# Attention's head: the first transposition moved ahead of seven pairs of maxima, four pairs caught up inside the first unit

## The chip, the cores and the metric

The kernel runs on one core of one Trainium2 chip. The metric is the device time in microseconds (us); lower is better.

## The reference

A token embedding, one attention block and one mixture of experts. The change lies in the attention, of which this is the core (4 sequences of 2048 tokens, width 256, 16 heads of 16):

```python
h = jnp.take(L0_tok_weight, x, axis=0)
h = h + attn(layernorm(h), ...)
h = h + ffn(layernorm(h), ...)          # router, 32 experts, top 1

def attn(x, ...):
    query = heads(ct_q @ Wu_q_w + Wu_q_b) + heads(rope(ct_q @ Wq_r_w + Wq_r_b))
    key = heads(ct_kv @ Wu_k_w + Wu_k_b) + heads(rope(x @ Wk_r_w + Wk_r_b))
    value = heads(ct_kv @ Wu_v_w + Wu_v_b)
    attn = softmax(einsum('bhqd,bhkd->bhqk', query, key) / scale)
    return einsum('bhqk,bhkd->bhqd', attn, value) ... @ Wo_w + Wo_b
```

The softmax subtracts each row's true maximum over the keys before the exponential.

## The kernel before

Three stages follow one another. The first (phase A) makes queries, keys and values and writes them to DRAM. The second (`phase_b`) is the attention, 8 steps long. The third (phase C) is the output projection, the router and the experts. The change touches `phase_b` alone, and in it only the instructions of the tensor engine (PE).

**Units, groups, pairs.** A step handles 8 units; a unit is 512 queries of 4 heads. Two kinds of work are done on each unit, one unit apart.

- *Maxima.* A unit has 32 *pairs* (`MAX_UNIT`). One pair (`maximum` for h = 1, then h = 0, L848 to L868) is two matmuls of 128 queries against 512 keys, one for the upper and one for the lower 64 rows of the array, into one of two PSUM buffers `ps_m`. The vector engine (DVE) reduces each pair to row maxima (`reduce_max`, L1016). A pair waits (`maxima_ok`) until the pair two before it, whose buffer it takes, has been reduced. After the 32nd pair of a unit DVE takes the maximum over all keys (`neg_max`, L1022), GpSimd (POOL) splits it into three bf16 parts (L810 to L816, `split_ok`), PE transposes these (`turn`, L881), ScalarE (ACT) copies the result (`copy_rows`, L975), and SyncE (SP) issues two DMAs (`max_rows`, L733) that place it as extra rows below the unit's queries.
- *Scores.* With these rows the score matmul (`score`, L897) gives scores with the maximum already subtracted. ACT takes the exponential (L1001), and a weighted sum with the values follows (`weigh`, L914, 8 instructions for half of a group). The first score of a unit waits for the rows (`rows_in`).

A unit's scores go in 16 *groups* of 4 heads against 128 keys. The loop `step_of` (L932) writes PE's order out by hand: each half of a group is score, two maxima (one pair, for a later unit), score, and half a weighted sum that belongs to the group two before (`LAG`). In group 2 of a unit both halves of that sum stand at the end of the group; the very first unit has no sums before that. In group 13 (`TURN`) the next unit's transposition takes the place of a score's bank.

**The head.** `LEAD` is 42: the pairs run 42 ahead of the loop. So before the first score PE issues 42 pairs in one go, waits for the split of unit 0, transposes, waits until the constant ones are in (`ones_in`), and enters the loop, whose first score waits for the rows:

```python
for n in range(-LEAD, 0):
    maximum(0, n, 1)
    maximum(0, n, 0)
...
may_turn(0, 0, None)
turn(0, BANKS - 1)
pe.wait_ge(ones_in, 2 * 2 * 16)
```

Every engine executes its instructions in the order in which they are issued; what stands behind a waiting instruction waits too. Pairs are counted from 1 below: the 35th pair is the one with `n = -LEAD + 34`.

Of the kernel before, what the change touches and what calls it, by code (L numbers as in the profile page):

```python
# [37 lines left out]
QUAD = 4  # L38
# [571 lines left out]
def phase_b(nc, block, sem, dram, stage, first_heads, router, attention):  # L610
# [10 lines left out]
    MAX_UNIT = HP * QT * KC  # L621
    STEPS = QUADS // 2
    LEAD = MAX_UNIT + 10
# [2 lines left out]
    RING = 16  # L626
    SLOTS_PV = RING // QUAD
    TURN = 13

    def places(last):  # L630

        order = []
        for n in range(TILES):
            lu, k, j = n // PER_UNIT, n // QUAD % KT, n % QUAD
            if k == TURN and j == 0 and not (last and lu == UNITS - 1):
                order.append(("turn", lu + 1))
            order.append(("tile", n))
        bank_of, uses_before, turn_before, turn_bank = {}, {}, {}, {}
        used, latest = [0] * BANKS, [None] * BANKS
        for place, (kind, i) in enumerate(order):  # L640
            bank = place % BANKS
            if kind == "turn":
                turn_bank[i] = bank, used[bank]
                latest[bank] = i
            else:
                bank_of[i], uses_before[i], turn_before[i] = bank, used[bank], latest[bank]
                used[bank] += 1
                latest[bank] = None
        return bank_of, uses_before, turn_before, turn_bank, used
# [4 lines left out]
    with ExitStack() as ctx, ExitStack() as within:  # L654
# [192 lines left out]
        def _(pe):  # L847
            def maximum(step, n, h):  # L848

                m = n + LEAD
                lu, g = m // MAX_UNIT, m % MAX_UNIT
                par, qt = (lu // 4) % 2, lu % 4
                p, t, c = g // (QT * KC), g // KC % QT, g % KC
                if h and not (n < 0 and m < 2):
                    pe.wait_ge(maxima_ok[m % 2], step * (MAXIMA // 2) + m // 2)
                if h and g == 0 and qt == 0:

                    if n == -LEAD:
                        pe.wait_ge(early_in, EARLY)  # L860
                    else:
                        pe.wait_ge(stacks_in[par], step * LOADS + (lu // 8 + 1) * LOADS - (0 if par else EARLY))
                if h and n == MAX_UNIT - LEAD:
                    pe.wait_ge(stacks_in[0], LOADS - EARLY)
                rows = slice(BASE * h, BASE * h + SROWS)
                mm = pe.matmul(ps_m[m % 2][:, h, :], queries_r[par][rows, qt, p, t * P:(t + 1) * P],  # L866
                               keys_r[par][rows, p, c * 512:(c + 1) * 512], start=True, stop=True)
                if h == 0:  # L868
                    mm.then_inc(maxima_ps, 1)

            def may_turn(step, lu, uses):

                pe.wait_ge(split_ok, step * UNITS + lu + 1)
                pe.wait_ge(rows_ok, step * UNITS + lu)
                if uses is not None:
                    bank, before = uses
                    pe.wait_ge(probs_ok[bank], step * PER_BANK[bank] + before)

            def turn(lu, bank):

                pe.transpose(ps_s[bank][:].bitcast(BF16)[0:PARTS * QUAD * QT, 0:P], neg_split[:, lu % 2].rearrange("p h r b -> p (h r b)"), ident[:]).then_inc(rows_ps, 1)  # L881

            def score(step, n, at, first):

                lu, k, p, h = n // PER_UNIT, n // QUAD % KT, n % QUAD // 2, n % 2
                par, qt = (lu // 4) % 2, lu % 4
                bank = at[0][n]
                pe.wait_ge(probs_ok[bank], step * PER_BANK[bank] + at[1][n])
                if at[2][n] is not None:
                    pe.wait_ge(rows_ok, step * UNITS + at[2][n] + 1)  # L890
                if first and n == BANKS - 1:
                    pe.wait_ge(rows_ok, 1)
                if n % PER_UNIT == 0:

                    pe.wait_ge(rows_in[lu % 2], step * (UNITS // 2 * ROW_LOADS) + (lu // 2 + 1) * ROW_LOADS)
                rows = slice(BASE * h, BASE * h + MROWS)
                pe.matmul(ps_s[bank][:], keys_r[par][rows, p, k * P:(k + 1) * P],  # L897
                          queries_r[par][rows, qt, p, :], start=True, stop=True).then_inc(scores_ok, 1)

            def weigh(step, n, at, half):  # L900

                lu, k = n // PER_UNIT, n // QUAD % KT
                par = (lu // 4) % 2
                bank = at[0][n + QUAD - 1]
                cols = slice(half * (CH // 2), (half + 1) * (CH // 2))
                if half == 0:
                    pe.wait_ge(probs_ok[bank], step * PER_BANK[bank] + at[1][n + QUAD - 1] + 1)
                if k == 0 and half == 0:

                    pe.wait_ge(weighted_ok, step * UNITS + lu)  # L910
                    if lu % 4 == 0:
                        pe.wait_ge(vals_in[par], step * 32 + 32)
                for j in range(QUAD):
                    mm = pe.matmul(ps_o[32 * j:32 * j + 32, cols], vals[:, par, k, VW * j:VW * (j + 1)],  # L914
                                   probs[:, (n + j) % RING, cols], start=k == 0 and half == 0, stop=k == KT - 1 and half == 1)
                if half:
                    mm.then_inc(pv_ok[n // QUAD % SLOTS_PV], 1)
# [1 line left out]
            pe.wait_ge(stage.trans_copied, NCH)  # L919
            pe.wait_ge(stage.latents_copied, 2 * NCH)  # L920
            pe.wait_ge(stage.values_copied, 2 * NCH)
            for n in range(-LEAD, 0):
                maximum(0, n, 1)
                maximum(0, n, 0)
            pe.wait_ge(ident_ok, 1)
# [1 line left out]
            pe.wait_ge(stage.full_ok[1], 2 * NCH)  # L927
            may_turn(0, 0, None)
            turn(0, BANKS - 1)
            pe.wait_ge(ones_in, 2 * 2 * 16)  # L930

            def step_of(step, first, last):  # L932
                at = PLACES[1 if last else 0]
                for n in range(0, TILES, QUAD):
                    lu, k = n // PER_UNIT, n // QUAD % KT
                    turns = k == TURN and not (last and lu == UNITS - 1)
                    if turns:
                        may_turn(step, lu + 1, at[3][lu + 1])
                    more = not (last and n // 2 + LEAD >= MAXIMA)
                    for half in range(2):  # L940
                        i = n + 2 * half
                        if turns and half == 0:
                            if more:
                                maximum(step, i // 2, 1)
                            turn(lu + 1, at[3][lu + 1][0])
                            score(step, i, at, first)
                        else:
                            score(step, i, at, first)
                            if more:
                                maximum(step, i // 2, 1)  # L950
                        if more:
                            maximum(step, i // 2, 0)
                        score(step, i + 1, at, first)
                        halves = (0, 1) if k == LAG and half else () if k == LAG else (half,)
                        for part in halves:
                            if n >= LAG * QUAD:
                                weigh(step, n - LAG * QUAD, at, part)
                            elif not first:
                                weigh(step - 1, TILES + n - LAG * QUAD, PLACES[0], part)

            step_of(0, True, False)
            for step in range(1, STEPS - 1):
                step_of(step, False, False)
            step_of(STEPS - 1, False, True)
            for n in range(TILES - LAG * QUAD, TILES, QUAD):
                for half in range(2):
# [3 lines left out]
        def _(act):  # L970
            def copy_rows(step, lu, bank):
                act.wait_ge(rows_ps, step * UNITS + lu + 1)

                act.wait_ge(rows_in[lu % 2], step * (UNITS // 2 * ROW_LOADS) + (lu // 2) * ROW_LOADS)
                act.activation(neg_rows[:, lu % 2, :], ps_s[bank][:].bitcast(BF16)[0:PARTS * QUAD * QT, 0:P], ACT.Copy).then_inc(rows_ok, 1)  # L975
# [9 lines left out]
            def step_of(step, first, last):  # L985
                at = PLACES[1 if last else 0]
                for n in range(TILES):
                    lu, k, j = n // PER_UNIT, n // QUAD % KT, n % QUAD
                    bank = at[0][n]
                    if k == TURN and j == 0 and not (last and lu == UNITS - 1):  # L990
                        copy_rows(step, lu + 1, at[3][lu + 1][0])
# [754 lines left out]
```

## Time and profile before

| | us |
|---|---|
| median of 3 runs | 3335.95 (3335.52 to 3338.67) |
| the profiled execution | 3340.24 |
| its span | 3338.3 |
| PE busy | 3216.4 (96%) |
| DVE busy | 2908.5 (87%) |
| ACT busy | 2467.4 (74%) |

All times of the trace are microseconds from the start of the span. Phase A ends, for PE, at about 280; the attention's head runs from there to 334.5, and its loop to about 2940.
### The profile page before, as it was taken

The page shows a single profiled execution, that of the slowest core. Times are in us where ns is not written, and L with a number is a line of the kernel's source. Part 1 is how long each engine was busy: PE and PEld are TensorE (multiplying, and loading weights), DVE is VectorE, ACT ScalarE, POOL GpSimd, SP SyncE. Part 2 cuts the span into 40 slices and gives each one's busy share as a digit, 9 for nine tenths or more (in the row PEclk, how much of TensorE's full clock was granted, in tenths as well). Part 3 has the DMA queues.
Part 4 walks back from the last instruction along what each step waited for, and adds up shares of the span by engine and source line. Part 5 has one row for each costly group of instructions (what it writes and reads, how often), then busy time and mean ns, then how long its engine had stood idle before and what let it go on. Part 6 is the DMA issues. An engine that isn't in the chain of part 4 may idle for free. (4 is left out here: it accounts for less than half of the span.)

```text
span 3338.3 us, 67582 instructions
## 1 busy us (share of the span) xinstructions
PE 3216.4 (96%) x27520; PEld 1382.3 (41%) x27520; DVE 2908.5 (87%) x3157; ACT 2467.4 (74%) x4578; POOL 568.8 (17%) x752
## 2 busy tenths in 40 slices
PE   7997999999999999999999999999999999986998
PEld 3443333333333333333333333333333333375666
DVE  6889999999999999999999999999999999476222
ACT  3331888888888888888888888888888888932221
POOL 7882000000000000000000000000000000056233
PEclk9997999999999999999999999999999999987999
DMA  6894213131313131313131222222122220078663
GB/s 205 254 294 147 55 54 69 40 72 37 72 37 72 40 72 40 71 37 72 41 84 36 72 43 66 51 58 51 58 47 58 48 83 21 31 236 281 219 234 100
DMA packets 250466, 305.40 MB, mean 91 GB/s; under 512 B 45013, under 2 KB 177662, under 8 KB 244780
## 3 DMA queue, kind: packets, MB, share of 16 engines
q1 hardware_dynamic: 238124, 271.63, 29.1%
q0 software_dynamic: 12032, 29.45, 2.6%
q8 instruction: 217, 3.56, 0.5%
q14 instruction: 93, 0.76, 0.1%
HBM read 165.81 MB, written 139.23 MB: 91 GB/s over the span
## 5 line engine op out<-in xcount | busy, mean ns | idle before, releaser
L1016 DVE TENSOR_REDUCE max_parts<-ps_m 128x2 f32<-128x1024 f32 x2048 | 2487.1, 1223 | 86.8 <-PE ps_m L866 75.8
L1001 ACT ACTIVATE probs<-ps_s 128x512 f32<-128x512 f32 x4096 | 2216.4, 597 | 313.4 <-PE ps_s L897 169.7
L866 PE MATMUL ps_m<-keys,queries 48*128 48x512 f32 x4096 | 1489.1, 454 | 18.2 <-DVE max_parts L1016 18.2
L897 PE MATMUL ps_s<-queries,keys 51*128 51x512 f32 x4096 | 1483.1, 447 | 12.7 <-DMA queries<-neg_rows 3.4
L914 PE MATMUL ps_o<-probs,vals 128*32 128x256 f32 x16384 | 1296.1, 391 | 0.0
L897 PEld LDWEIGHTS ps_s<-queries,keys 51*128 51x128 f32 x4096 | 610.5, 185 | 836.6 <-issue 789.9
L866 PEld LDWEIGHTS ps_m<-keys,queries 48*128 48x128 f32 x4096 | 597.2, 187 | 77.7 <-DVE max_parts L1016 51.2
L914 PEld LDWEIGHTS ps_o<-probs,vals 128*32 128x32 f32 x16384 | 330.1, 108 | 722.2 <-issue 704.0
L822 POOL TENSOR_TENSOR heads_out<-weighted,recip_rows 128x512 f32<-128x512 f32 x63 | 80.8, 1283 | 2147.8 <-DMA recip_rows<-recip_rows_dram 2147.8
L1646 DVE TENSOR_TENSOR hidden<-ps_u,silu 128x320 f32<-128x320 f32 x64 | 31.5, 492 | 133.1 <-PE ps_u L1578 133.1
L1622 ACT ACTIVATE silu<-ps_g 128x320 f32<-128x320 f32 x64 | 28.0, 437 | 147.6 <-PE ps_g L1578 147.6
L1551 POOL DMA_INDIRECT out<-result,tokens_d x80 | 77.8, 973 | 179.2 <-DVE result L1652 159.7
L520 ACT ACTIVATE parts<-full 128x1024 fp32r<-128x1024 f32 x32 | 33.8, 1057 | 97.2 <-DVE full L566 72.0
L1652 DVE SCALAR_TENSOR_TENSOR result<-ps_y,rows_d 128x256 f32<-128x256 f32 x80 | 38.7, 484 | 54.7 <-PE ps_y L1589 54.7
L404 POOL TENSOR_TENSOR parts<-full,parts 128x1024 fp32r<-128x1024 f32 x32 | 75.6, 2362 | 36.0 <-ACT parts L520 35.7
L1578 PE MATMUL ps_g<-rows_td,w_gate 128*128 128x320 f32 x256 | 77.7, 448 | 0.5 <-issue 0.5
L1321 ACT ACTIVATE rows_c<-resid,shift_c,rstd_c 128x256 f32<-128x256 f32 x64 | 33.2, 589 | 57.7 <-POOL shift_c L1216 57.7
L1578 PE MATMUL ps_u<-rows_td,w_up 128*128 128x320 f32 x256 | 74.1, 432 | 0.0
L1254 PE MATMUL ps_p<-w_o,att_t 128*128 128x256 f32 x256 | 71.7, 443 | 2.5 <-DVE resid L1349 2.5
L1589 PE MATMUL ps_y<-w_down,hidden 128*64 128x256 f32 x640 | 72.6, 382 | 0.7 <-DVE hidden L1646 0.7
L566 DVE SCALAR_TENSOR_TENSOR full<-ps_r,b_cols,sums 128x512 f32<-128x512 f32 x64 | 45.1, 746 | 31.5 <-POOL sums L396 28.5
L1239 POOL DMA_INDIRECT slot_rows<-rows_c,slot x64 | 63.4, 991 | 20.8 <-issue 15.4
(108 smaller groups left out, 1574.6 us busy)
## 6 DMA issues: line engine op xcount, KB each, us to landing
slot_rows<-empty SPq DMA_DIRECT2D x16, 1290.0 KB, 5.2
rows_d<-slot_rows SPq DMA_DIRECT2D x16, 1290.0 KB, 8.5
vext<-val SPq DMA_DIRECT2D x64, 256.0 KB, 5.2
halves_q<-parts SPq DMA_DIRECT2D x64, 256.0 KB, 3.7
halves_k<-parts SPq DMA_DIRECT2D x64, 256.0 KB, 3.1
keys<-halves_k SPq DMA_DIRECT2D x32, 512.0 KB, 8.1
queries<-halves_q SPq DMA_DIRECT2D x128, 128.0 KB, 3.3
vals<-vext SPq DMA_DIRECT2D x32, 512.0 KB, 5.5
```

The lines of the kernel that those rows point to most:

```text
L404: pool.tensor_tensor(parts[:, k % 2, x, 1].bitcast(F32R), full[:, x], parts[:, k % 2, x, 0], ALU.subtract).then_inc(low_ok[x], 1)
L822: pool.tensor_tensor(heads_out[:, lu % 2, :], weighted[:, lu % 2, :], recip_rows[:, lu % 2, :], ALU.mult).then_inc(heads_ok, 1)
L866: mm = pe.matmul(ps_m[m % 2][:, h, :], queries_r[par][rows, qt, p, t * P:(t + 1) * P], keys_r[par][rows, p, c * 512:(c + 1) * 512], start= ...
L897: pe.matmul(ps_s[bank][:], keys_r[par][rows, p, k * P:(k + 1) * P], queries_r[par][rows, qt, p, :], start=True, stop=True).then_inc(scores ...
L914: mm = pe.matmul(ps_o[32 * j:32 * j + 32, cols], vals[:, par, k, VW * j:VW * (j + 1)], probs[:, (n + j) % RING, cols], start=k == 0 and ha ...
L1001: act.activation(probs[:, n % RING, :], ps_s[bank][:], ACT.Exp, scale=SCALE).then_inc(probs_ok[bank], 1)
L1016: dve.tensor_reduce(max_parts[:, lu % 2, :, p, t, c], ps_m[m % 2][:], AX.X, ALU.max).then_inc(maxima_ok[m % 2], 1)
L1239: pool.indirect_dma_start(dram["slot_rows"], bass.IndirectOffsetOnAxis(ap=slot[:, k, t:t + 1], axis=0), rows[:, k, t, :], None, bounds_che ...
L1254: mm = pe.matmul(ps_p[:, t // 2, t % 2 * DM:(t % 2 + 1) * DM], att_t[:, k, d, t * P:(t + 1) * P], w_o[:, d, :], start=d == 0, stop=d == KD ...
L1551: pool.indirect_dma_start(out, bass.IndirectOffsetOnAxis(ap=tokens[:, k, i:i + 1], axis=0), result[:, k % 2, i, :], None, bounds_check=T - ...
L1578: mm = pe.matmul(bank[m][:, 0:CAP], w[:, k, KD * e + d, m * P:(m + 1) * P], by_half[:, :, e, :], start=d == 0, stop=d == KD - 1)
L1589: mm = pe.matmul(ps_y[n % 2][e * HALF:(e + 1) * HALF, 0:DM], hidden[:, k % 2, e, f, i * HALF:(i + 1) * HALF], w_down[:, k, (FF // P) * e + ...
```

## The change

PE issues the transposition of unit 0's maxima behind the 35th pair instead of the 42nd (`TURN_LEAD` = 35), then three more pairs (36 to 38), and then enters the loop. There the pairs run four behind their former place at first (`behind`); in groups 3, 6, 9 and 11 of the first unit (`CATCH_UP`) one extra pair stands ahead of the group's first score. From group 11 on the order is that of the kernel before. The number of instructions on every engine is the same, and the order on DVE, ACT, POOL and SP is unchanged.

```diff
--- before.py
+++ after.py
@@ -626,6 +626,8 @@
     RING = 16
     SLOTS_PV = RING // QUAD
     TURN = 13
+    TURN_LEAD = MAX_UNIT + 3
+    CATCH_UP = (3, 6, 9, 11)
 
     def places(last):
 
@@ -919,7 +921,7 @@
             pe.wait_ge(stage.trans_copied, NCH)
             pe.wait_ge(stage.latents_copied, 2 * NCH)
             pe.wait_ge(stage.values_copied, 2 * NCH)
-            for n in range(-LEAD, 0):
+            for n in range(-LEAD, TURN_LEAD - LEAD):
                 maximum(0, n, 1)
                 maximum(0, n, 0)
             pe.wait_ge(ident_ok, 1)
@@ -927,29 +929,38 @@
             pe.wait_ge(stage.full_ok[1], 2 * NCH)
             may_turn(0, 0, None)
             turn(0, BANKS - 1)
+            for n in range(TURN_LEAD - LEAD, -len(CATCH_UP)):
+                maximum(0, n, 1)
+                maximum(0, n, 0)
             pe.wait_ge(ones_in, 2 * 2 * 16)
 
             def step_of(step, first, last):
                 at = PLACES[1 if last else 0]
+                behind = len(CATCH_UP) if first else 0
                 for n in range(0, TILES, QUAD):
                     lu, k = n // PER_UNIT, n // QUAD % KT
+                    if first and n // QUAD in CATCH_UP:
+                        maximum(step, n // 2 - behind, 1)
+                        maximum(step, n // 2 - behind, 0)
+                        behind -= 1
                     turns = k == TURN and not (last and lu == UNITS - 1)
                     if turns:
                         may_turn(step, lu + 1, at[3][lu + 1])
                     more = not (last and n // 2 + LEAD >= MAXIMA)
                     for half in range(2):
                         i = n + 2 * half
+                        m = i // 2 - behind
                         if turns and half == 0:
                             if more:
-                                maximum(step, i // 2, 1)
+                                maximum(step, m, 1)
                             turn(lu + 1, at[3][lu + 1][0])
                             score(step, i, at, first)
                         else:
                             score(step, i, at, first)
                             if more:
-                                maximum(step, i // 2, 1)
+                                maximum(step, m, 1)
                         if more:
-                            maximum(step, i // 2, 0)
+                            maximum(step, m, 0)
                         score(step, i + 1, at, first)
                         halves = (0, 1) if k == LAG and half else () if k == LAG else (half,)
                         for part in halves:
```

## Rows read from the trace of the kernel before

**Rows 1.** the page's first part, its busy engines, and PEclk over 40 slices.

```profile
PE 3216.4 (96%) x27520; PEld 1382.3 (41%) x27520; DVE 2908.5 (87%) x3157; ACT 2467.4 (74%) x4578; POOL 568.8 (17%) x752
...
PEclk9997999999999999999999999999999999987999
```

**Rows 2.** windows: start:end, length, busy time (count) of PE, PEld, DVE, ACT, POOL, granted clock, DMA.

```profile
310.00:320.00 10.00, 6.97 (x20) 2.59 (x18) 10.00 (x10) 0.00 (x0) 0.00 (x0) 0.50 0.00 0
...
344.00:345.00 1.00, 1.00 (x8) 0.20 (x8) 0.32 (x1) 0.75 (x2) 0.00 (x0) 0.50 0.00 0
345.00:346.00 1.00, 1.00 (x12) 0.30 (x4) 0.91 (x1) 0.34 (x1) 0.00 (x0) 0.70 0.00 0
346.00:347.00 1.00, 1.00 (x14) 0.34 (x12) 0.66 (x1) 0.89 (x2) 0.00 (x0) 1.00 0.00 0
```

**Rows 3.** timeline of PE, head: start, length, line, tiles, shape, count, [idle before <-releaser].

```profile
322.14 0.80 PE L866 MATMUL ps_m<-keys,queries 48*128 48x512 f32 x2 [0.59 <-DVE max_parts L1016]
...
330.06 0.79 PE L866 MATMUL ps_m<-keys,queries 48*128 48x512 f32 x2 [0.34 <-DVE max_parts L1016]
330.78 0.30 PE L881 MATMUL ps_s<-ident_b,neg_split 128*48 128x128 bf16 x1
334.51 0.76 PE L897 MATMUL ps_s<-queries,keys 51*128 51x512 f32 x1 [3.43 <-DMA queries<-neg_rows]
...
337.02 0.80 PE L866 MATMUL ps_m<-keys,queries 48*128 48x512 f32 x2
...
340.41 0.86 PE L866 MATMUL ps_m<-keys,queries 48*128 48x512 f32 x2
...
341.56 1.93 PE L914 MATMUL ps_o<-probs,vals 128*32 128x256 f32 x16
343.43 0.79 PE L897 MATMUL ps_s<-queries,keys 51*128 51x512 f32 x1
...
344.02 0.62 PE L897 MATMUL ps_s<-queries,keys 51*128 51x512 f32 x1
```

**Rows 4.** timeline of DVE over the head.

```profile
320.87 11.39 DVE L1016 TENSOR_REDUCE max_parts<-ps_m 128x2 f32<-128x1024 f32 x10
335.74 6.88 DVE L1016 TENSOR_REDUCE max_parts<-ps_m 128x2 f32<-128x1024 f32 x6 [3.47 <-PE ps_m L866]
344.68 1.23 DVE L1016 TENSOR_REDUCE max_parts<-ps_m 128x2 f32<-128x1024 f32 x1 [2.06 <-PE ps_m L866]
346.35 18.59 DVE L1016 TENSOR_REDUCE max_parts<-ps_m 128x2 f32<-128x1024 f32 x15 [0.44 <-PE ps_m L866]
```

**Rows 5.** one tile, 284 to 370: shortest, median and longest reduction of a pair in ns.

```profile
L1016 DVE TENSOR_REDUCE max_parts<-ps_m x68: 1211/1217/1227, 284.4 to 368.7; 128x2 f32<-128x1024 f32 x68
```

**Rows 6.** timeline of POOL: the last piece of unit 0's split.

```profile
321.99 0.22 POOL L816 TENSOR_TENSOR neg_split<-neg_rest,neg_split 128x16 bf16<-128x16 f32 x1
```

**Rows 7.** timeline of ACT: the copy of the transposed maxima.

```profile
331.12 0.27 ACT L975 ACTIVATE neg_rows<-ps_s 48x128 f32<-48x128 bf16 x1 [45.66 <-PE ps_s L881]
```

**Rows 8.** timeline of SP: the two DMAs that bring them to the queries.

```profile
331.41 1.48 SPq L733 DMA_DIRECT2D queries<-neg_rows  x2
```

**Rows 9.** timeline of PE: start of group 3's second half, then a later half.

```profile
345.58 0.49 PE L897 MATMUL ps_s<-queries,keys 51*128 51x512 f32 x1
...
348.06 0.50 PE L897 MATMUL ps_s<-queries,keys 51*128 51x512 f32 x1
348.06 0.73 PE L866 MATMUL ps_m<-keys,queries 48*128 48x512 f32 x2
348.40 0.40 PE L897 MATMUL ps_s<-queries,keys 51*128 51x512 f32 x1
348.73 0.64 PE L914 MATMUL ps_o<-probs,vals 128*32 128x256 f32 x8
349.30 0.50 PE L897 MATMUL ps_s<-queries,keys 51*128 51x512 f32 x1
```

**Rows 10.** timeline of PE: the pair that opens group 13 of unit 0.

```profile
369.13 0.49 PE L866 MATMUL ps_m<-keys,queries 48*128 48x512 f32 x1
```

## The prediction

> **What bounds the kernel now.** I read the page first, for the whole span: PE is busy 96% of it, DVE 87% and ACT 74% [rows 1]. The reader is to see that the change can only matter at one spot of the clock's row, the low digit in slice 4 (250 to 334 us), and in what follows until the order of work is the old one again. So the next view is the timeline of PE over the head. It falls into three parts.
>
> (1) *Maxima alone*, to 330.9. A pair of matmuls starts every (330.06 - 322.14) / 7 = 1.131 us, each time released by a reduction of DVE [rows 3]. PE is busy 6.97 of 10 us at the granted clock of 0.50, that is 1.2 GHz, while DVE is busy 10.00 of 10 [rows 2]. DVE sets this part: 1.131 us for each pair.
>
> (2) *The gap.* The transposition stands behind the 42nd pair at 330.78; the first score starts at 334.51, and PE was idle 3.43 us before it, released by the DMA of the rows [rows 3]. Between lie ACT's copy at 331.12 and two DMAs from 331.41 [rows 7, 8]. DVE finishes what it has and then stands still for 3.47 us [rows 4].
>
> (3) *The loop.* Groups 0 and 1 and the first half of group 2 have no weighted sums. There the pairs again come at DVE's pace: six reductions in 6.88 us [rows 4]. Then 16 sum instructions keep PE from 341.56 to 343.43, and DVE has nothing for 2.06 us [rows 3, 4]. In 345 to 346 the granted clock is 0.70 and after it 1.00 [rows 2]. From there a half takes 1.24 us (348.06 to 349.30) [rows 9] and 15 reductions take 18.59 us, 1.239 each [rows 4]. The reduction itself is no longer there: single ones take 1211 to 1227 ns in both parts [rows 5], and could come every 1.131 us, as they overlap a little. So in the loop PE sets the pace and DVE has 0.108 us to spare in each half.
>
> **The change, part by part.** Nothing is added or removed, so the sum is what the seven pairs give and what the four take back.
>
> *The transposition moves up by seven pairs.* The 35th pair is the one at 322.14. The transposition stood 330.78 - 330.06 = 0.72 us behind the start of the pair before it [rows 3]; so it would stand at 322.86. What it waits for, the split, ends at 321.99 + 0.22 = 322.21 [rows 6]: 0.65 us of cover. The step from the transposition to the first score was 334.51 - 330.78 = 3.73 us; nothing in it depends on where it stands, since ACT does nothing else at that time and the copy is its first instruction in either order. DMA is at a share of 0.00 in the stretch 310 to 320 [rows 2]. So the first score can start at 322.86 + 3.73 = 326.59, which is 7.92 us earlier. SP's six constant loads stand behind the row DMAs and come as much earlier; nobody in the head waits for them.
>
> *The wait is covered.* Pairs 36 to 38 start at 323.27, 324.40 and 325.54, and the last ends at 326.34. PE has 0.25 us left to wait. DVE, at 1.131 from 320.87 (the 33rd reduction), starts the 37th at 325.39 and the 38th at 326.53. A pair starts 337.02 - 335.74 = 1.28 us after the reduction that frees its buffer began [rows 3, 4], so the 39th, the first of the loop, may start at 326.67, and DVE loses nothing at all. If the rows landed later, PE would wait with the 39th pair behind the score, and every microsecond beyond the first 0.3 would be lost whole.
>
> *Groups 0 to 2* hold pairs 39 to 44 at DVE's pace: the 44th starts at 326.67 + 5 x 1.131 = 332.33. Before, the sixth pair of the loop started at 340.41 and group 3 began at 343.43, 3.02 later [rows 3]. So group 3 begins at 335.35: **8.08 us earlier** than before (the 0.16 beyond 7.92 is the time for which DVE was starting up again).
>
> *The extra pair in group 3.* DVE has run dry behind the 16 sum instructions, as it did before for 2.06 us [rows 4], so PE waits for nobody. The pair takes one place in which the two halves of the array work side by side: 344.02 - 343.43 = 0.59 us at 1.2 GHz [rows 3], 348.40 - 348.06 = 0.34 us at 2.4 GHz [rows 9]. No row shows the clock of that moment; I take 0.59, since before, too, this half was at the lower level.
>
> *The extra pairs in groups 6, 9 and 11.* Call the group's start 0. The reduction of the half before began at -1.24 + 0.77 = -0.47, as a reduction begins 0.77 behind its half's start: the pair ends at 0.73 [rows 9], and 0.04 is handover (346.35 against 345.58 [rows 4, 9]). The extra pair takes the free buffer at 0. The group's first score goes at 0.34. The regular pair needs the other buffer, which is free at -0.47 + 1.28 = 0.81; the second score follows at 0.81 + 0.34, the sums 0.33 later, and the next half at 1.48 + 0.57 = 2.05 in place of 1.24. So each costs 0.81, of which 0.34 is PE's own work and 0.47 a wait for DVE. Before the next one, DVE's delay (0.11 after one half) is gone. What is queued behind the wait on PE is the second score and the sums; ACT, which is idle until the second score comes, waits for that. Bounds: 0.34 if the wait is hidden, 1.13 if a whole reduction is paid. I take 0.81, which rests on the handover as measured, and keep both ends.
>
> Here a rule bears that speaks against the change: the Trainium skill, "TensorE: Matmul & The Clock Gate", section "Part 3: Packing small matmuls — row/col tiling", says that weight loads may be pulled ahead only into another row group and that matmuls keep strict order. By it the second score can't pass the waiting maximum, and the time is the one forecast; if it could, three times 0.47 would be hidden and the time 1.4 us lower. The row of the pair at 337.02 [rows 3] shows the waiting, but no row shows a score passing one.
>
> *The neighbours.* The 64th pair, the last of unit 1's maxima, is now the extra pair of group 11 instead of the last one of group 10, about 1 us later in the order. Its reduction, the final maximum and the split take about 3.3 us from group 11's start; the transposition in group 13 comes 2.05 + 1.24 + 2.48 = 5.77 after that start. So 2.4 us of cover are left; if it were gone, PE would wait there by what is missing.
>
> *Sum:* 8.08 - 0.59 - 3 x 0.81 = 5.06 us. From group 11 on, PE does the same work in the same order to the end, and it is busy there nearly without a gap, so the 5.1 us arrive whole. The profiled execution would go from 3340.24 to 3335.2, its span from 3338.3 to 3333.2. The median is 4.29 below that execution: 3335.95 - 5.06 = **3330.9 us**, 0.15% less. About 0.2%, or 6.7 us, is what a measurement of this kernel can tell from no change, so the forecast itself falls under "same".
>
> **The rivals.**
>
> *A, the forecast:* 3330.9, with 3329.4 to 3332.3 as its own range. It holds when the clock rises about as far behind group 2's sums as it did (some 4 us behind 341.56), 1 us either way.
>
> *B, cheaper catch-up or an earlier clock:* all four pairs at 0.34 give 8.08 - 1.36 = 6.7 us. If the clock rises before group 2's sums, these take 2 x 0.57 for 1.87, and group 3's first half 1.24 for 2.15 (345.58 - 343.43 [rows 3, 9]): 1.6 us more. So 3327.6 to 3329.3. For it speaks that DVE stood idle 2.06 + 0.44 us in just this stretch; against it that the idle time lies ahead of group 4, and the extra pairs behind it.
>
> *C, DVE stays the bound through unit 0:* four whole reductions, 4 x 1.13 = 4.5, leave 3.6 us, and a clock that rises 1.5 halves later takes another 1.5 x 0.91 = 1.4. So 3332.4 to 3333.8. For it speaks that 28 pairs at 1.131 make 31.7 us, as long as the stretch from group 0 to group 11 was; against it that the new wait gives DVE time in the halves that it lengthens.
>
> *D, no gain:* the transposition waits at its new place for the split or the rows, and the pairs behind it with it. The 0.65 us of cover would have to be gone by several us. About 3336.
>
> *E, slower:* the clock stays low in the loop. Its place is groups 3 to 10: each half at 1.2 GHz takes 2.15 instead of 1.24, 0.91 more. After 5 to 6 more low halves the gain is gone, after 13 (28 us more at 1.2 GHz) the kernel is over 0.2% slower, 3343. What speaks for it: 50 us of maxima at DVE's pace, with PE 70% busy, left the clock at 0.50 [rows 2], and the extra pairs add waits for DVE. Against it: each wait is 0.47 us in 5, and between them the loop is as dense as before. The rule for it is in the same page of the Trainium skill, "Part 1: The HAM clock gate (the "warmup" mystery)": throttled is the default and activity releases it. The trace agrees: 0.50 in the maxima, 1.00 soon after the first sums [rows 2]; by the rule the earlier sums bring an earlier rise, that is, A.
>
> **How the numbers follow.** A 0.63, B 0.16, C 0.14, D 0.04, E 0.03. The range 3328.0 to 3333.9 takes in A and C and most of B; D, E and B's lower end, about 0.12, are left out. Faster by over 0.2% (below 3329.3) is B and the edge of A, where the runs scatter by 3 us: 0.18. Slower by over 0.2% is E: 0.03. Same: 0.79.
>
> **What would show it.** In the changed trace: the transposition near 322.9, the first score near 326.6 with under 0.5 us of idle PE before it, DVE without a break from the 33rd to the 44th reduction, group 3's start near 335.3, and then, in groups 6, 9 and 11, a first half of 2.05 us with a wait for DVE in it. Unit 1's transposition, in the group that opened at 369.13 [rows 10], would come 5.1 us earlier. A first score after 327.5 would make the first step wrong; catch-up halves of 1.6 us would show B, a DVE without idle time until group 11 C, and a granted clock of 0.50 beyond group 4 E.

## The result and the profile after

The changed kernel takes 3331.49 us (median of 22 runs, 3329.05 to 3348.29) against 3337.47 (22 runs, 3334.84 to 3347.84) for the kernel before: a ratio of 0.9983, 95% interval 0.9975 to 0.9990, that is 5.7 us (3.3 to 8.3). Forecast were 5.06. That is 0.17%, less than the 0.2% that the prediction gave as what can be told from no change; the interval leaves out 1 all the same. The profiled execution took 3333.38 us, its span 3331.5. Of the 6.8 us between the two spans, 1.17 lie in phase A, which the change doesn't touch: DVE's first reduction started at 284.42 before and at 283.25 after. To compare the heads I therefore count from that reduction, or take 1.17 off.

PE over the changed head, in the order of the steps (start, length, line, tiles, shape, count, idle time before and its releaser):

```profile
320.98 0.80 PE L868 MATMUL ps_m<-keys,queries 48*128 48x512 f32 x2 [0.59 <-DVE max_parts L1027]
321.70 0.30 PE L883 MATMUL ps_s<-ident_b,neg_split 128*48 128x128 bf16 x1
...
324.37 0.80 PE L868 MATMUL ps_m<-keys,queries 48*128 48x512 f32 x2 [0.34 <-DVE max_parts L1027]
325.42 0.76 PE L899 MATMUL ps_s<-queries,keys 51*128 51x512 f32 x1 [0.25 <-DMA queries<-neg_rows]
325.50 1.10 PE L868 MATMUL ps_m<-keys,queries 48*128 48x512 f32 x2
...
327.93 0.80 PE L868 MATMUL ps_m<-keys,queries 48*128 48x512 f32 x2
...
331.32 0.86 PE L868 MATMUL ps_m<-keys,queries 48*128 48x512 f32 x2
...
332.47 1.93 PE L916 MATMUL ps_o<-probs,vals 128*32 128x256 f32 x16
334.33 0.80 PE L868 MATMUL ps_m<-keys,queries 48*128 48x512 f32 x2
...
336.50 0.50 PE L899 MATMUL ps_s<-queries,keys 51*128 51x512 f32 x1
...
342.69 0.50 PE L868 MATMUL ps_m<-keys,queries 48*128 48x512 f32 x2
343.04 0.40 PE L899 MATMUL ps_s<-queries,keys 51*128 51x512 f32 x1
343.51 0.50 PE L868 MATMUL ps_m<-keys,queries 48*128 48x512 f32 x2
343.85 0.40 PE L899 MATMUL ps_s<-queries,keys 51*128 51x512 f32 x1
344.17 0.64 PE L916 MATMUL ps_o<-probs,vals 128*32 128x256 f32 x8
344.74 0.50 PE L899 MATMUL ps_s<-queries,keys 51*128 51x512 f32 x1
```

The transposition stands behind the 35th pair at 321.70; worked out were 322.86 - 1.17 = 321.69. The first score starts at 325.42, with 0.25 us of idle PE in place of 3.43 [rows 3]; worked out were 325.42 and 0.25. It comes 42.17 us after the first reduction, 50.09 before. The chain between them, in the rows of POOL, ACT and SP (the counterparts of [rows 6 to 8]):

```profile
320.83 0.22 POOL L818 TENSOR_TENSOR neg_split<-neg_rest,neg_split 128x16 bf16<-128x16 f32 x1
```

```profile
322.04 0.27 ACT L986 ACTIVATE neg_rows<-ps_s 48x128 f32<-48x128 bf16 x1 [37.75 <-PE ps_s L883]
```

```profile
322.34 1.48 SPq L735 DMA_DIRECT2D queries<-neg_rows  x2
```

The split ends at 321.05, 0.65 us ahead of the transposition, as worked out. DVE's rows show what the cover did:

```profile
283.25 36.28 DVE L1027 TENSOR_REDUCE max_parts<-ps_m 128x2 f32<-128x1024 f32 x32
...
319.71 13.82 DVE L1027 TENSOR_REDUCE max_parts<-ps_m 128x2 f32<-128x1024 f32 x12
335.17 23.42 DVE L1027 TENSOR_REDUCE max_parts<-ps_m 128x2 f32<-128x1024 f32 x20 [1.65 <-PE ps_m L868]
```

Twelve reductions, the 33rd to the 44th, run in one stretch where [rows 4] had ten, a gap of 3.47 us and six. Then DVE is idle for 1.65 us behind group 2's sums, and from 335.17 on 20 reductions come every 1.17 us without a gap that the view shows. DVE's own pace is 1.131, so it has little to spare now, but it isn't the bound throughout: behind group 6's extra pair four reductions follow 1.13 us apart (starts from 342.23 to 346.76), then three 1.24 apart, PE's pace (346.76 to 350.47).

Group 6 opens at 342.69 with its extra pair. The regular pair follows only at 343.51, 0.82 behind it, and the next half at 344.74: 2.05 us, where a half takes 1.24. Groups 9 and 11 took 2.05 and 2.06 as well. The second score (343.85) stands behind the waiting pair; it doesn't pass it. That is the Trainium skill's strict order ("TensorE: Matmul & The Clock Gate", section "Part 3: Packing small matmuls — row/col tiling"), and here the trace agrees.

The granted clock (windows: start:end, length, busy time and count of PE, PEld, DVE, ACT, POOL, granted clock, DMA share, GB/s) rises at 336.0, 3.5 us behind the start of the sums; before it was 4.0 us [rows 2]:

```profile
335.00:336.00 1.00, 1.00 (x10) 0.35 (x10) 0.83 (x1) 0.41 (x1) 0.00 (x0) 0.50 0.00 0
336.00:337.00 1.00, 1.00 (x12) 0.39 (x12) 1.00 (x2) 0.68 (x2) 0.00 (x0) 0.99 0.00 0
```

ACT's copy of unit 1's rows, which follows the transposition in group 13, comes 85.41 us after the first reduction before and 79.96 after: 5.45 us are won in the head and unit 0. From there to the copy of the last unit, 62 units later, the two traces take 2507.76 and 2507.35 us; from that copy to the end 460.71 and 460.94. So the loss and the gain lie in the first 80 us, and what is won there arrives. (That the long stretch agrees to 0.4 us is in part chance: over the thirteen traces it took 2503.20 to 2509.04.)

Before:

```profile
369.83 0.27 ACT L975 ACTIVATE neg_rows<-ps_s 48x128 f32<-48x128 bf16 x1 [0.31 <-PE ps_s L881]
```

After:

```profile
363.21 0.27 ACT L986 ACTIVATE neg_rows<-ps_s 48x128 f32<-48x128 bf16 x1 [0.31 <-PE ps_s L883]
```

### The profile page after: what moved, and what is told of

It reads as the page before. It is cut to its first block and busy times, and to the rows that moved or that the text cites. A ratio compares the mean times of both kernels' runs of the same rounds, so it can differ in the third digit from the quotient of the medians.

```text
span 3331.5 us, 67582 instructions
## 1 busy us (share of the span) xinstructions
PE 3214.4 (96%) x27520; PEld 1380.3 (41%) x27520; DVE 2908.7 (87%) x3157; ACT 2467.8 (74%) x4578; POOL 568.9 (17%) x752
```

## The experiments

All are small edits of the changed kernel, timed with the kernel before beside them in each set. "First score" and "copy" are counted from DVE's first reduction; the copy is that of unit 1's rows. "Rise" is the time from the start of group 2's sums to the moment at which the granted clock goes from 0.50 to 1.00.

| kernel | median, us | before, us | ratio (95%) | first score | copy | rise |
|---|---|---|---|---|---|---|
| before | | | | 50.09 | 85.41 | 4.0 |
| changed | 3331.49 | 3337.47 | 0.9983 (0.9975 to 0.9990) | 42.17 | 79.96 | 3.5 |
| all_42_ahead | 3337.79 | 3339.04 | 0.9996 (0.9985 to 1.0008) | 46.24 | 81.38 | 3.5 |
| no_pairs_behind_turn | 3337.46 | 3339.04 | 0.9994 (0.9985 to 1.0003) | 45.56 | 88.13 | 15 |
| short_reductions | 3331.40 | 3339.04 | 0.9980 (0.9970 to 0.9990) | 42.18 | 78.11 | 2.7 |
| lead_38_turn_14 | 3330.93 | 3339.04 | 0.9974 (0.9964 to 0.9984) | 42.23 | 79.12 | 2.5 |
| changed_again | 3331.57 | 3337.79 | 0.9980 (0.9970 to 0.9989) | 42.28 | 89.22 | 26 |
| all_42_again | 3333.91 | 3337.79 | 0.9986 (0.9977 to 0.9994) | 46.24 | 83.68 | 8 |
| no_pairs_again | 3333.98 | 3337.79 | 0.9987 (0.9978 to 0.9996) | 45.56 | 83.11 | 3.2 |
| warm_head | 3333.24 | 3337.79 | 0.9987 (0.9979 to 0.9996) | 42.55 | 80.28 | 3.0 |
| warm_clock | 3328.27 | 3337.57 | 0.9969 (0.9957 to 0.9980) | 42.46 | 78.11 | at 1.00 all through the head |
| lead_38_warm | 3326.78 | 3337.57 | 0.9965 (0.9953 to 0.9977) | 42.46 | 77.56 | at 1.00 all through the head |
| lead_38_again | 3330.73 | 3337.57 | 0.9986 (0.9976 to 0.9997) | 42.16 | 79.31 | 2.5 |

The copy and the rise are those of one profiled execution each; the medians are of 7 to 22 runs. In the three rows with a lead of 38 (two kernels) the copy stands one group later (2.46 us).

### One part alone: the early transposition without the catch-up

```diff
-    CATCH_UP = (3, 6, 9, 11)
+    CATCH_UP = ()
```

> The transposition stays behind the 35th pair, but all 42 pairs run before the loop and none is caught up. If DVE paces the head (1.131 us a pair), the rows land 4 us before the 42nd pair is issued, the idle 3.43 us of PE vanish, the first score comes about 46.5 us after DVE's first reduction (50.09 in the kernel before, 42.17 in the changed one), and the whole is some 3.5 us faster than the kernel before: more than nothing, less than the 5.7 of the full change. If instead the place of the transposition alone carried the gain, it would be as fast as the changed kernel or, without the catch-up, 2.4 us faster than that.

> All 42 pairs ahead, once more, to have it beside the changed kernel. First score 46.2 us after the first reduction, unit 1's transposition 1.4 to 1.9 us later (from the first reduction) than in the changed kernel, if the clock rises at the same place; 3.5 to 4 us faster than the kernel before. If the catch-up cost as much as it gives, the two would be equal.

The first score came at 46.24 in both traces, 3.85 us earlier than before, without a wait for the rows (PE's timeline, first trace):

```profile
324.80 0.30 PE L883 MATMUL ps_s<-ident_b,neg_split 128*48 128x128 bf16 x1
...
332.00 0.80 PE L868 MATMUL ps_m<-keys,queries 48*128 48x512 f32 x2 [0.34 <-DVE max_parts L1027]
332.59 0.62 PE L899 MATMUL ps_s<-queries,keys 51*128 51x512 f32 x1
```

The transposition is as early as in the changed kernel, but the score stands behind the 42nd pair. So an early transposition is worth 3.85 us at the first score, and the four pairs taken out of the head the other 42.17 against 46.24, 4.07. At unit 1's copy 1.42 of these 4.07 are left (79.96 against 81.38, at the same rise of 3.5 us): the catch-up has taken back the rest. The times agree in direction only: the first set can't tell the kernel from the one before, the second gives 4.7 us (2.0 to 7.7). Why they scatter so much is the question of "The clock" below.

### The other part undone: no pair behind the transposition

```diff
-    TURN_LEAD = MAX_UNIT + 3
+    TURN_LEAD = MAX_UNIT + 6
```

> The transposition stands behind the 38th pair with no pair behind it; the four catch-up pairs stay. If the three pairs of the changed kernel are what covers the copy and the DMAs, PE is idle again for about 3.4 us before the first score, which comes 45.6 us after DVE's first reduction (42.17 in the changed kernel), DVE stands idle some 3.4 us as well, and the catch-up costs what it did: 1.5 to 2.2 us faster than the kernel before, 3.4 slower than the changed one. If the cover does nothing, because DVE would have needed the time anyway, it is as fast as the changed kernel.

> No pair behind the transposition, once more. If the late rise of the clock in its first trace (15 us behind group 2's sums) belongs to this order of work, it comes again, and the kernel is 2 to 3 us slower than the kernel before; if it is chance, the clock rises some 2 to 4 us behind the sums, unit 1's transposition comes 1.5 to 2.2 us earlier than in the kernel before, and the time falls by as much.

```profile
325.70 0.30 PE L883 MATMUL ps_s<-ident_b,neg_split 128*48 128x128 bf16 x1
329.41 0.76 PE L899 MATMUL ps_s<-queries,keys 51*128 51x512 f32 x1 [3.40 <-DMA queries<-neg_rows]
```

PE is idle for 3.40 us again, DVE for 3.44, and the first score comes at 45.56, 3.4 us later than in the changed kernel. The three pairs behind the transposition are what covers the copy and the two DMAs: shown by both traces. The expected 1.5 to 2.2 us of gain lie inside both intervals (0.9994 and 0.9987). The late rise of the clock in the first trace, 15 us, didn't come again (3.2).

### What an extra pair costs

```diff
-    dve.tensor_reduce(..., ps_m[m % 2][:], AX.X, ALU.max)...
+    cols = CH // 4 if isinstance(step, int) and step == 0 and n in (8, 9, 15, 16, 20, 21) else CH
+    dve.tensor_reduce(..., ps_m[m % 2][:, :, 0:cols], AX.X, ALU.max)...
```

> The changed kernel, with the reductions of the extra pairs of groups 6, 9 and 11 and of the pair ahead of each (six of 2048) over 128 of 512 keys only, so these six maxima are incomplete; the matmuls are all there. If 0.47 of the 0.81 us that each of these groups pays is a wait for DVE, the first halves of the three groups fall from 2.05 to 1.58 us, the second maxima of the group start 0.34 instead of 0.82 behind the first, and the kernel is 1.4 us faster than the changed one. If the price is PE's own (or a limit of ACT), the halves stay at 2.05; if the whole reduction were paid (1.13), they would fall by more than 0.47.

The same half of group 6, on PE:

```profile
343.15 0.73 PE L868 MATMUL ps_m<-keys,queries 48*128 48x512 f32 x3
343.49 0.62 PE L899 MATMUL ps_s<-queries,keys 51*128 51x512 f32 x2
343.73 0.39 PE L868 MATMUL ps_m<-keys,queries 48*128 48x512 f32 x1
344.04 0.64 PE L916 MATMUL ps_o<-probs,vals 128*32 128x256 f32 x8
344.61 0.50 PE L899 MATMUL ps_s<-queries,keys 51*128 51x512 f32 x1
```

It takes 344.61 - 343.15 = 1.46 us, not 2.05, and groups 9 and 11 take 1.46 too. So of the 0.81 us only 0.22 are PE's own and 0.59 are the wait for DVE; I had put it at 0.34 and 0.47. The copy comes at 78.11, 1.85 us earlier than in the changed kernel's first trace; of this 3 x 0.59 = 1.77 are explained by the three groups. At the median (0.9980 against 0.9983) the two can't be told apart.

### The clock

The changed kernel again, unedited:

> The changed kernel once more, beside the others of this set. If the 2.17 us of group 3's first half (0.57 less than worked out) belong to the kernel, they come again; if they are the moment at which the granted clock rises, which differed from trace to trace (2.2 to 4.0 us behind the start of group 2's sums, once 15), they come out anywhere between 1.6 and 2.8 and the rise beside them. First score 42.17 us after DVE's first reduction and 2.05 us in groups 6, 9 and 11 in either case (at 2.4 GHz); 5 to 6 us faster than the kernel before.

The median is nearly the same, 3331.57. But its profiled execution had a span of 3337.8, and PE's timeline shows why: half after half at the lower clock.

```profile
332.86 1.93 PE L916 MATMUL ps_o<-probs,vals 128*32 128x256 f32 x16
334.72 0.79 PE L868 MATMUL ps_m<-keys,queries 48*128 48x512 f32 x2
...
337.31 0.79 PE L899 MATMUL ps_s<-queries,keys 51*128 51x512 f32 x1
...
348.11 0.79 PE L868 MATMUL ps_m<-keys,queries 48*128 48x512 f32 x2
...
350.69 0.79 PE L899 MATMUL ps_s<-queries,keys 51*128 51x512 f32 x1
...
359.25 0.50 PE L899 MATMUL ps_s<-queries,keys 51*128 51x512 f32 x1
```

The clock (windows, columns as above) rises at 359.1:

```profile
344.00:346.00 2.00, 2.00 (x14) 0.54 (x14) 1.06 (x2) 1.09 (x2) 0.00 (x0) 0.50 0.00 0
...
358.00:359.00 1.00, 1.00 (x10) 0.20 (x8) 0.57 (x1) 0.99 (x2) 0.00 (x0) 0.50 0.00 0
359.00:360.00 1.00, 1.00 (x12) 0.38 (x12) 0.66 (x1) 0.30 (x2) 0.00 (x0) 0.95 0.00 0
```

The rise came 26 us behind the start of the sums, and the copy at 89.22 instead of 79.96. The same program had it 3.5 us behind in the first trace. So the moment isn't a property of the change, and the 2.17 us of group 3's first half in the first trace belong to that moment and not to the kernel. PE was busy without a gap in all of the 26 us. Over the eleven traces in which the head ran at 1.2 GHz it lay between 2.5 and 4.0 us eight times, and at 8, 15 and 26 us once each. A half at the lower clock takes 2.16 us instead of 1.24.

Every run, profiled or not, comes with its mean granted clock over the whole span. Of the 22 runs of the changed kernel the 17 below 3335 us have 0.981 to 0.983, the five above have 0.976 to 0.980; of the 12 runs of changed_again the nine below have 0.981 to 0.983, the three above 0.979 or 0.980. So the long executions are those with more time at the lower clock. Where in them that time lay is known only for the profiled ones.

This trace also gives the price of an extra pair where the clock is low: group 3's first half took 337.31 - 334.72 = 2.59, group 6's 350.69 - 348.11 = 2.58, so 0.43 more than 2.16, and no wait for DVE.

Can the clock be had earlier? Two kernels add matmuls that nobody reads. The first puts two small ones behind each of the pairs 25 to 38:

```diff
+    def spin(n):
+        if n >= 24 - LEAD:
+            for _ in range(2):
+                pe.matmul(ps_o[:, 0:P], ident[:], ident[:], start=True, stop=True)
+    pe.wait_ge(ident_ok, 1)
     for n in range(-LEAD, TURN_LEAD - LEAD):
         maximum(0, n, 1)
         maximum(0, n, 0)
-    pe.wait_ge(ident_ok, 1)
+        spin(n)
...
     for n in range(TURN_LEAD - LEAD, -len(CATCH_UP)):
         maximum(0, n, 1)
         maximum(0, n, 0)
+        spin(n)
```

> The changed kernel, with two small extra matmuls (128x128 bf16, into the sums' buffer, overwritten later) behind each of the pairs 25 to 38, in the 0.34 us for which PE waits for DVE. They use the whole array. If activity of that kind raises the clock before the loop, DVE's pace and the first score (42.17) stay, the 16 sums of group 2 take 1.1 us instead of 1.9, group 3 begins 1.5 us earlier, its first half then waits for DVE like the others (2.05), and the kernel is 1.3 to 1.6 us faster than the changed one, with less scatter. If the clock stays at 1.2 GHz there, nothing changes, or the extra matmuls delay the pairs.

The granted clock stayed at 0.50 until 339.6, 3.0 us behind the sums' start, as in the kernels without these matmuls. DVE waited 1.09 us for the first pair, which now stands behind the wait for the identity. Nothing was won.

The second keeps PE dense from the end of phase A on, with fp32 matmuls:

```diff
+    def spin(into, times):
+        for _ in range(times):
+            pe.matmul(into, ident_f[:], ident_f[:], start=True, stop=True)
+    pe.wait_ge(ident_in, 16)
+    spin(ps_m[1][:, 0, 0:P], 12)
     for n in range(-LEAD, TURN_LEAD - LEAD):
         maximum(0, n, 1)
         maximum(0, n, 0)
+        if n == 1 - LEAD:
+            pe.wait_ge(stage.terms_ok[1], 4 * NCH)
+            pe.wait_ge(stage.full_ok[1], 2 * NCH)
+            spin(ps_o[:, 0:P], 4)
+        elif n > 1 - LEAD:
+            spin(ps_o[:, 0:P], 2)
     pe.wait_ge(ident_ok, 1)
-    pe.wait_ge(stage.terms_ok[1], 4 * NCH)
-    pe.wait_ge(stage.full_ok[1], 2 * NCH)
...
     for n in range(TURN_LEAD - LEAD, -len(CATCH_UP)):
         maximum(0, n, 1)
         maximum(0, n, 0)
+        spin(ps_o[:, 0:P], 2)
...
     score(step, i + 1, at, first)
+    if first and n < LAG * QUAD:
+        spin(ps_o[:, 0:P], 1)
```

> The changed kernel, with extra fp32 matmuls of 128x128 that nobody reads: 12 ahead of the first pair, 4 behind the second, 2 behind each later pair of the head and 1 in each half of groups 0 and 1, to keep PE dense from the end of phase A on, where the clock was still 1.00. The head stays at DVE's pace if the clock holds (a pair and two extra matmuls then take about 0.95 of 1.131 us). If the moment at which the clock rises is what scatters the times of the head, the granted clock is 1.00 throughout, group 3 begins about 1.4 us earlier than in the changed kernel, unit 1's transposition no later than 78.5 us after the first reduction in every execution (79.7 and 89.2 in the two traces of the changed kernel), the median falls by 1.5 to 3 us and the runs above 3335 get rare. If the clock falls all the same, each pair takes up to 1.7 instead of 1.131 us and the kernel is up to 20 us slower. If the scatter has another source, the median may fall by 1.4 us, but the spread stays.

Windows of this kernel, then its PE and DVE:

```profile
300.00:310.00 10.00, 10.00 (x56) 6.36 (x54) 10.00 (x10) 0.00 (x0) 0.00 (x0) 1.00 0.03 6
...
336.00:338.00 2.00, 2.00 (x20) 0.76 (x16) 2.00 (x3) 1.45 (x4) 0.00 (x0) 1.00 0.00 0
...
350.00:352.00 2.00, 1.93 (x16) 0.75 (x14) 1.99 (x3) 1.55 (x3) 0.00 (x0) 1.00 0.00 0
```

```profile
327.18 0.47 PE L899 MATMUL ps_s<-queries,keys 51*128 51x512 f32 x1 [0.18 <-DMA queries<-neg_rows]
327.18 0.71 PE L868 MATMUL ps_m<-keys,queries 48*128 48x512 f32 x2
...
333.31 1.07 PE L916 MATMUL ps_o<-probs,vals 128*32 128x256 f32 x16
334.31 0.50 PE L868 MATMUL ps_m<-keys,queries 48*128 48x512 f32 x2
```

```profile
321.18 37.05 DVE L1040 TENSOR_REDUCE max_parts<-ps_m 128x2 f32<-128x1024 f32 x32
```

The granted clock is 1.00 from the end of phase A to 352 and beyond. The 16 sums take 1.07 us instead of 1.93, and DVE reduces 32 pairs in 37.05 us without a gap that the view shows, one every 1.16 us where its own pace is 1.13. The copy comes at 78.11, and none of the 7 runs lies above 3332.4 us, where 5 of 22 of the changed kernel lay above 3335; seven runs are few for a statement on the scatter. By the ratio it is 10.3 us below the kernel before (6.7 to 14.4), where the changed kernel was 5.7 and 6.7 in its two sets; the intervals overlap a little. Which of the differences from warm_head (fp32 in place of bf16, more of them, and from the end of phase A on) kept the clock up wasn't taken apart. The rule that throttled is the default and activity releases it (the Trainium skill, "TensorE: Matmul & The Clock Gate", section "Part 1: The HAM clock gate (the "warmup" mystery)") agrees with these rows: the clock didn't fall in this head, where in the kernel before it stood at 0.50 in the maxima, with PE busy 6.97 of 10 us [rows 2]. It doesn't agree with changed_again, where PE was busy without a gap for 26 us at 0.50, nor with warm_head, where PE was busy 4.71 of 5 us from 320 to 325 and the clock stayed at 0.50. There the measurement decides.

### No catch-up at all

```diff
-    LEAD = MAX_UNIT + 10
+    LEAD = MAX_UNIT + 6
...
-    TURN = 13
+    TURN = 14
...
-    CATCH_UP = (3, 6, 9, 11)
+    CATCH_UP = ()
```

> A lead of 38 pairs for the whole attention, so that nothing is caught up, and every later transposition in group 14 instead of 13, which leaves about 0.3 us between the end of the split and its place, and about 1 us between the rows and the next unit's first score. If both covers hold in all 63 later units, the 3 x 0.81 of the catch-up are saved and 4 halves at the end go from 1.09 to 1.24 us (0.6 us): 7 us faster than the kernel before, about 1.5 faster than the changed one. If one cover is gone, each unit loses some tenths, and 0.3 in each would make it 19 us slower instead.

> The lead of 38 pairs once more, beside the other two: first score 42.2 us after the first reduction, unit 1's transposition (one group later) 78.8 to 79.2 us after it if the clock rises within 4 us of group 2's sums, later by 0.9 us for each half at 1.2 GHz beyond that; 7 us faster than the kernel before at the median.

The first score comes at 42.2 as in the changed kernel, and the copy at 79.12 and 79.31 (expected 78.8 to 79.2), that is 76.7 and 76.9 without the one group by which it stands later: 3.3 and 3.1 us ahead of the changed kernel's 79.96. Of these, 3 x 0.81 = 2.43 are the catch-up's; of the rest, 0.66 lie in group 3's first half, which took 1.51 us in both traces against 2.17. What the missing extra pair and what the earlier rise (2.5 us against 3.5) give of that wasn't taken apart. Both covers held. From unit 1's copy to the last unit's the two traces took 2508.84 and 2503.20 us, where the changed kernel took 2507.35 and 2504.44: no tenths are lost per unit. The ratios, 0.9974 and 0.9986, lie on both sides of the expected 7 us (0.9979), and their intervals overlap with the changed kernel's. By the traces it is the better order; by the medians alone that isn't settled.

Both together:

> The same extra matmuls on the kernel with a lead of 38 pairs and the later transpositions in group 14. If the two effects are independent, 8.5 to 10 us faster than the kernel before, with a scatter as small as that of the one with the extra matmuls alone; if the catch-up's price and the clock's are the same loss seen twice, no faster than the lead of 38 alone.

3326.78 us, 11.7 us below the kernel before (7.7 to 15.7), and no run of 8 above 3332. The copy less the one group comes at 75.10 (77.56 - 2.46), 4.86 us ahead of the changed kernel's. The lead of 38 alone gave 3.1 to 3.3 and the extra matmuls alone 1.85, so the two effects add up and aren't the same loss seen twice. In time it beats the kernel before. Its median is 4.0 us below that of the lead of 38 alone in the same set, but the intervals still meet (up to 0.9977, and from 0.9976); that it beats the extra matmuls alone (0.9965 against 0.9969) isn't shown.

## Why the prediction came out as it did

**The head.** The step from the order of the pairs to the first score held to 0.01 us: 321.70 and 325.42, with the 1.17 us of phase A taken off. The two experiments on its parts show that it was for the stated reasons: without the three pairs behind the transposition the 3.4 us of idle time are back, and with the four pairs back in the head the score stands behind the 42nd pair and comes at 46.24.

**Groups 0 to 2.** Worked out was a group 3 that begins 50.93 us after the first reduction; it began at 51.08 (334.33 - 283.25), 0.15 later. The step that failed is "DVE loses nothing at all". At DVE's pace the 39th reduction would have begun at 326.50; it began at 326.64:

```profile
326.64 1.23 DVE L1027 TENSOR_REDUCE max_parts<-ps_m 128x2 f32<-128x1024 f32 x1
```

Its pair stands beside the first score (row at 325.50) and took 1.10 us, where the pairs ahead of it took 0.80. The third pair of the loop follows 1.29 us behind that reduction, at 327.93, which is 2.51 us behind the first score. In the kernel before it was 2.51 too (334.51 to 337.02), so the 0.16 us that the prediction put down to DVE starting up again weren't won. What delays the pair beside the score wasn't taken apart.

**The extra pair in group 3** is the term that was mis-sized. I put 0.59 us, a full place at 1.2 GHz. Its half took 2.17 us against 2.15 before, so 0.02. Two things are mixed in the 0.57 between. A pair costs less of PE than a place: 0.43 at 1.2 GHz and 0.22 at 2.4, by changed_again and short_reductions; that is 0.16. The other 0.41 are luck: wholly at the lower clock the half took 2.58 (changed_again), but here the clock rose within it.

**Groups 6, 9 and 11** cost 0.81 each, as worked out; its two parts were 0.22 and 0.59 instead of 0.34 and 0.47. That the sum was right while the parts were not is no accident: the wait for the buffer sets the place of the regular pair, whatever PE does in the meantime.

**The sum** was 5.06 and the trace gave 5.45 at unit 1's copy: + 0.57 from group 3's half, - 0.15 from groups 0 to 2. Without the 0.41 of the clock the two misses cancel nearly, + 0.16 and - 0.15. That the time itself, 3331.49, came within 0.6 us of the 3330.9 forecast is partly chance as well: the kernel before has a median of 3337.47 here, 1.5 above the one of three runs from which the forecast was counted, and the medians lie 5.98 apart, 0.9 more than forecast.

**The rivals.** B expected all four pairs at 0.34 and an earlier clock; the waits of 0.82 us rule out its first part. C expected four whole reductions to be paid, 1.13 each: 0.81 were paid in three groups and no wait in group 3, and DVE had caught up with PE before the next extra pair. D is ruled out by the first score. E, which I gave 0.03, was underrated: the clock did stay low for 26 us in one execution of this very kernel, from group 3 into group 8. It wasn't for E's reason, as no extra pair waited for DVE while the clock was low in that trace, and the kernel without catch-up had a rise at 8 us too; and the argument against E (the loop is as dense as before) was no protection, as PE was busy without a gap and the clock stayed at 0.50. What sets the moment of the rise stays open. The low clock doesn't decide the comparison only because the kernel before has the same spread: its 22 runs reach 3347.84, those of the changed kernel 3348.29.

## What to carry to other kernels

Where an engine waits for a chain of small steps, find the latest point at which the chain's input is ready and put just enough independent work behind it to fill the chain's length; here three pairs of 1.13 us against 3.73 us. Work that is pushed back from a stretch paced by one engine into a stretch paced by another costs what the first engine needs there: count its spare time and the buffers between the two, not the second engine's time. Before the head of a long dense loop, look at the granted clock in more than one execution: the moment at which it rises can move by more than the whole change.

## What was not expected

The same program reached 2.4 GHz 3.5 us behind the first sums in one execution and 26 us behind in another, a difference of 9.3 us at unit 1's copy, more than the change itself. And matmuls that nobody reads, which kept the granted clock at 1.00 through the head, were worth some 4 us on top of the reordering by the ratios: 0.9969 with them, 0.9983 and 0.9980 without, with intervals that overlap a little. In the trace 1.85 us of it lie ahead of unit 1's copy; where the rest comes from isn't shown.
